# Four wide gate pieces of the unrouted tiles made at the second half's first slots

## What was changed

The gate and up matmuls of wide pieces 0 to 3 are issued ahead of slots 0 (pieces 0 and 1), 1 and 2 of half 1, in banks 4 to 7. ScalarE's silu and VectorE's product with up are made there too, and the product is kept in a part of the buffer of gathered rows that is not filled yet. The product with the shares and the w2 matmul of these pieces stand at the head of the last stage. VectorE's weights 10 to 15 move from ahead of slot 0 into slots 0 to 2. The routed tiles' work between pieces moves by some pieces.

```diff
+        EARLY, EARLY_AT = 4, [(0, 1), (2,), (3,)]
+        early = [yk[1][:, TH[1] - 3:, :, :].rearrange("p j k c -> p (j k c)")[:, e * WIDE[0]:(e + 1) * WIDE[0]] for e in range(EARLY)]
...
         def gates_of(e):
+            if e < EARLY:
+                return bank[4 + e % 2][:, 0:WIDE[0]], bank[6 + e % 2][:, 0:WIDE[0]]
...
 # ScalarE
+            def gate_piece(e):
+                i, here = place(e)
+                act.wait_ge(d_gu, 2 * e + 1 + e // PIECES)
+                ge(act, d_act, free_for(e))
+                act.activation(silu_e[i][:, here], gates_of(e)[0], ACT.Silu).then_inc(d_silu, 1)
...
+                    for e in EARLY_AT[t] if h and t < 3 else ():
+                        gate_piece(e)
                     slot(h, t, t % BODY, stages(t))
...
-                if e < TH[0]:
-                    weighted(e // GT, e % GT)
+                if EARLY <= e < EARLY + TH[0]:
+                    weighted((e - EARLY) // GT, (e - EARLY) % GT)
...
-                if e == 19:
+                if e == 23:
                     root_last(0)
...
-                if e == 38:
+                if e == 42:
                     root_last(1)
                     root_last(2)
...
-                if e in (44, 45):
-                    weighted(6, e - 44)
...
-            for e in range(HALVES * PIECES):
...
+            for e in range(EARLY, HALVES * PIECES):
+                gate_piece(e)
                 between(e)
             act.preload_act_table(ACT.Sqrt)
+            for j in range(by_act(6)):
+                weighted(6, j)
             turned_back(1)
...
 # VectorE
+            def early_piece(e):
+                i, here = place(e)
+                dve.wait_ge(d_silu, e + 1)
+                dve.wait_ge(d_gu, 2 * e + 2)
+                dve.tensor_tensor(early[e], silu_e[i][:, here], gates_of(e)[1], ALU.mult).then_inc(d_act, 1)
...
-                if e == 40:
+                if e == 43:
                     inverse_last(1)
-                if e == 41:
+                if e == 44:
                     inverse_last(2)
                     norm_d(0)
-                if e == 42:
+                if e == 45:
                     add_d(0)
-                if 42 <= e < 46:
-                    weigh_in_6(e - 42)
-                if e == 45:
-                    add_last(4)
-                if e == 46:
-                    add_last(5)
-                if e == 47:
-                    two_sums(6, by_act(6))
+                if 45 <= e < 48:
+                    weigh_in_6(e - 45)
...
+            for e in range(EARLY):
+                dve.wait_ge(d_share, e // 3 + 1)
+                dve.tensor_tensor(early[e], early[e], share_place(e), ALU.mult).then_inc(d_in, 1)
+            for e in range(EARLY, HALVES * PIECES):
...
+            weigh_in_6(3)
+            add_last(4)
+            add_last(5)
+            two_sums(6, by_act(6))
...
 # TensorE
+            def early_gates(e):
+                at, tokens = piece_at(e)
+                ge(pe, d_act, free_for(e))
+                pe.matmul(gates_of(e)[0], w1s[:, at], xd[:, tokens], start=True, stop=True).then_inc(d_gu, 1)
+                if e == 0:
+                    wait_apart(pe, b_yc[0], most[0] * BODY + 3 * BODY)
+                pe.matmul(gates_of(e)[1], w3s[:, at], xd[:, tokens], start=True, stop=True).then_inc(d_gu, 1)
...
-                    if h and t == 3:
-                        wait_apart(pe, b_yc[0], most[0] * BODY + 3 * BODY)
+                    for e in EARLY_AT[t] if h and t < 3 else ():
+                        early_gates(e)
+                    if h and t in (2, 3):
+                        pe.wait_ge(d_silu, t + 1)
+                    if h and t in (3, 4):
+                        pe.wait_ge(d_act, t)
                     slot(h, t, t // BODY, t % BODY, stages(t))
...
+            for q in range(2):
+                shares_of(q).then_inc(d_share, 1)
+            for e in range(EARLY, HALVES * PIECES + DEEP - 1):
                 if e < HALVES * PIECES:
                     gate_pieces(e)
-                if 0 < e <= PIECES:
+                if e == EARLY:
+                    pe.wait_ge(s_w2p, 16 * QUAD)
+                    out_piece(0)
+                    out_piece(1)
+                    pe.wait_ge(d_in, EARLY)
+                    shares_of(2)
+                if e == EARLY + 1:
+                    out_piece(2)
+                    out_piece(3)
+                if EARLY < e <= PIECES:
                     out_piece(e - 1)
```

More of the change, by code:

```diff
@@ L208, in sandwich_kernel @@
         s_three, s_fourth = sem("s_three"), sem("s_fourth")
-        a_first, c_sum, c_ve, c_std, c_rstd, c_shift, a_last, c_fin = (sem(n) for n in (
-            "a_first", "c_sum", "c_ve", "c_std", "c_rstd", "c_shift", "a_last", "c_fin"))
+        a_first, c_sum, c_ve, c_std, c_rstd, a_last, c_fin = (sem(n) for n in (
+            "a_first", "c_sum", "c_ve", "c_std", "c_rstd", "a_last", "c_fin"))
         d_gu, d_silu, d_act, d_in, d_y, v_comb = (sem(n) for n in ("d_gu", "d_silu", "d_act", "d_in", "d_y", "v_comb"))
-        d_turn, v_share = sem("d_turn"), sem("v_share")
+        d_turn, v_share, d_share = sem("d_turn"), sem("v_share"), sem("d_share")
         s_out = sem("s_out")
@@ L725, in norm_last @@
             def norm_last(g, n, pair):
-                act.wait_ge(c_shift, n + 1)
+                act.wait_ge(c_rstd, 2 * n + 2)
                 end = min(2 * pair + 2, routed(g))
@@ L736, in between @@
             def between(e):
-                if e < TH[0]:
-                    weighted(e // GT, e % GT)
-                if 15 <= e < 19:
-                    weighted(GH, e - 15)
-                if e == 19:
-                    root_last(0)
[L744 to L748, removed]
+                if EARLY <= e < EARLY + TH[0]:
+                    weighted((e - EARLY) // GT, (e - EARLY) % GT)
+                if 19 <= e < 23:
+                    weighted(GH, e - 19)
+                if e == 23:
+                    root_last(0)
+                if e in (24, 26, 27):
+                    norm_last(e - 24 - e // 26, 0, 0)
+                    norm_last(e - 24 - e // 26, 0, 1)
                 if e == 25:
                     turned_back(0)
-                if e in (27, 29, 31, 33):
-                    weighted(5, (e - 27) // 2)
-                if e == 38:
+                if e == 28:
+                    norm_last(3, 0, 0)
+                if e in (31, 33, 35, 37):
+                    weighted(5, (e - 31) // 2)
+                if e == 42:
                     root_last(1)
                     root_last(2)
-                if 40 <= e < 44:
-                    norm_last(4 + (e - 40) // 2, 1, e % 2)
-                if e in (44, 45):
-                    weighted(6, e - 44)
+                if 44 <= e < 48:
+                    norm_last(4 + (e - 44) // 2, 1, e % 2)
             def turned_back(n):
@@ L1260, in aside @@
                 if h:
+                    if t < 3:
+                        weights(2 * t + 10)
+                        weights(2 * t + 11)
                     if t < 6:
@@ L1305, in aside @@
                         weights(t - 15 + (t - 16) // 4)
+            def early_piece(e):
[3 more added lines that the diff above has]
+                dve.tensor_tensor(early[e], silu_e[i][:, here], gates_of(e)[1], ALU.mult).then_inc(d_act, 1)
             for h in range(HALVES):
-                if h:
-                    for n in range(10, 16):
-                        weights(n)
                 for t in range(FIXED[h]):
+                    for e in EARLY_AT[t] if h and t < 3 else ():
+                        early_piece(e)
                     if h == 0 and t == 20:
@@ L1346, in inverse_last @@
                 dve.reciprocal(rstd3[:, at], std3[:, at]).then_inc(c_rstd, 1)
-                dve.wait_ge(c_rstd, n + 1)
-                shift(shift3[:, at], mv3[:, at, :], rstd3[:, at]).then_inc(c_shift, 1)
+                dve.wait_ge(c_rstd, 2 * n + 1)
+                shift(shift3[:, at], mv3[:, at, :], rstd3[:, at]).then_inc(c_rstd, 1)
             def add_last(g):
@@ L1379, in between @@
             def between(e):
[L1381 to L1386, removed]
+                if EARLY + 4 <= e < EARLY + 16:
+                    sums((e - EARLY) // 4 - 1, (e - EARLY) % 4)
+                if e in (20, 21):
+                    sums(3, 2 * e - 40)
+                    sums(3, 2 * e - 39)
+                if e == 24:
                     inverse_last(0)
-                if 19 <= e < 23:
-                    sums(4, e - 19)
                 if 23 <= e < 27:
-                    add_last(e - 23)
-                if e == 29:
+                    sums(4, e - 23)
+                if 27 <= e < 31:
+                    add_last(e - 27)
+                if e == 31:
                     stats_d(0)
-                if e == 30:
+                if e == 32:
                     spread_d(0)
-                if 34 <= e < 38:
-                    sums(5, e - 34)
```

(65 more changed lines are left out.)

## The program it belongs to

```python
# E = 32 experts, K = 4 per token, H = 128 channels, I = 96 inner
router_logits = x @ gate_w.T
scores = sigmoid(router_logits)
_, topk_ids = top_k(scores + e_bias, K)
topk_w = scores at topk_ids; topk_w /= sum(topk_w)
combine = zeros(T, E).at[token, topk_ids].add(topk_w)
g = einsum('th,ehi->tei', x, w1)
u = einsum('th,ehi->tei', x, w3)
a = silu(g) * u * combine[:, :, None]
out = einsum('tei,eih->th', a, w2)
x = x + layernorm(out)
```

## Where the time went without the edit

| | |
|---|---|
| time, median of 3 runs | 343.05 us (342.06 to 344.37) |
| the profiled execution | 341.64 us, span 339.9 us |
| TensorE busy | 273.1 us (80%) |
| VectorE busy | 251.8 us (74%) |
| ScalarE busy | 215.5 us (63%) |
| GpSimd busy | 235.2 us (69%) |
| mean granted clock of TensorE | 0.898 |

### Its profile

One profiled execution on the slowest core, in us unless ns is written; L12 is line 12 of the kernel. 1 busy time (PEld: TensorE's weight loads), 2 busy tenths in 40 slices (PEclk: granted clock), 3 DMA queues, 4 the chain that ended last, 5 costly groups with the idle time before them and its releaser, 6 DMA issues.

```text
span 339.9 us, 6533 instructions
## 1 busy us (share of the span) xinstructions
PE 273.1 (80%) x1489; PEld 218.5 (64%) x1490; DVE 251.8 (74%) x952; ACT 215.5 (63%) x562; POOL 235.2 (69%) x273
## 2 busy tenths in 40 slices
PE   4665575674464989999978999999999999999950
PEld 2233243452343878898867989888776776899720
DVE  3789687787976578795465979744569987977796
ACT  6939779888815545555533556555588678865752
POOL 4397777767777777777745777777777777777500
PEclk9976789876755999999995999999999999999985
DMA  4999999961113456677645999886511211422222
GB/s 111 326 306 286 278 281 277 302 173 47 48 49 115 134 168 198 200 210 211 188 141 162 228 263 282 224 217 179 151 49 46 53 49 46 128 76 54 68 66 63
DMA packets 83999, 54.81 MB, mean 161 GB/s; under 512 B 8032, under 2 KB 80512, under 8 KB 83968
## 3 DMA queue, kind: packets, MB, share of 16 engines
q1 hardware_dynamic: 57472, 30.85, 33.4%
q0 software_dynamic: 6912, 14.17, 14.7%
q10 hardware_dynamic: 19584, 9.44, 9.7%
HBM read 25.07 MB, written 29.36 MB: 160 GB/s over the span
## 4 chain that ended last, share of the span: by engine, by line
PE 43%; POOL 22%; DVE 11%; issue 10%; ACT 8%; DMA 4%; SPq 1%; POOLq 0%; ACTq 0%; DVEq 0%
POOL xs_dram L433 22%; PE bank L1793 7%; PE bank L1804 7%; PE bank L1798 7%; PE bank L1724 7%; PE bank L1760 4%; PE bank L1719 3%; DMA xb<-xs_dram 2%; PE bank L1741 2%; PE bank L1568 2%; DVE st L786 1%; DVE hT L946 1%; DMA wi_raw<-in_L_attn_Wi_dram 1%; ACT ti_tr L505 1%; PE bank L1561 1%
## 5 line engine op out<-in xcount | busy, mean ns | idle before, releaser
L442 POOL DMA_INDIRECT yk<-ys_dram,row_ys x108 | 106.6, 987 | 39.0 <-issue 26.7
L433 POOL DMA_INDIRECT xs_dram<-xn_all,row_xs x108 | 108.1, 1001 | 35.9 <-issue 32.3
L1724 PE MATMUL bank<-w,xbT 128*128 x288 | 61.6, 338 | 0.0
L681 ACT COPY xbT<-bank 128x256 f32<-128x256 f32 x72 | 26.9, 373 | 37.0 <-PE bank L1719 35.6
L1192 DVE TENSOR_TENSOR act_a<-silu,bank 128x192 f32<-128x192 f32 x72 | 25.3, 351 | 31.2 <-ACT silu L684 29.0
L1724 PEld LDWEIGHTS bank<-w,xbT 128*128 128x128 f32 x288 | 47.1, 197 | 0.2
L1760 PE MATMUL bank<-w2s,aT 96*128 x288 | 45.6, 281 | 0.1
L1719 PE MATMUL bank<-ident,xb 128*128 128x128 f32 x144 | 30.5, 289 | 10.6 <-DMA xb<-xs_dram 10.5
L1760 PEld LDWEIGHTS bank<-w2s,aT 96*128 96x128 f32 x288 | 37.7, 191 | 1.9 <-issue 1.4
L1804 PE MATMUL bank<-at_at,xn_all 128*128 128x384 f32 (+1 forms) x96 | 34.9, 446 | 3.4 <-DVE at_at L1457 3.3
L684 ACT ACTIVATE silu<-bank 128x192 f32<-128x192 f32 x72 | 23.9, 332 | 20.2 <-PE bank L1724 19.2
(11 more groups left out here) (225 smaller groups left out, 509.1 us busy)
## 6 DMA issues: line engine op xcount, KB each, us to landing
xb<-xs_dram SPq DMA_DIRECT2D x144, 64.0 KB
ys_dram<-yb ACTq DMA_DIRECT2D x72, 128.0 KB
xs_dram<-zeros SPq DMA_DIRECT2D x2, 2048.0 KB, 10.3
ys_dram<-zeros SPq DMA_DIRECT2D x1, 2816.0 KB, 13.7
ys_dram<-zeros SPq DMA_DIRECT2D x1, 2560.0 KB
x_sb<-in_L_attn_x_dram SPq DMA_DIRECT2D x8, 256.0 KB, 5.2
xs_dram<-xn_all,row_xs POOLq DMA_INDIRECT x108
yk<-ys_dram,row_ys POOLq DMA_INDIRECT x108, 2.5
```

The lines of the kernel that those rows point to most:

```text
L433: pool.indirect_dma_start(out=xs[h], out_offset=bass.IndirectOffsetOnAxis(ap=row_xs[:, j, k:k + 1], axis=0), in_=xn2_all[:, j, :], in_offs ...
L442: pool.indirect_dma_start(out=yk[h][:, j - h * TP, k, :], out_offset=None, in_=ys[h], in_offset=bass.IndirectOffsetOnAxis(ap=row_ys[:, j, ...
L681: act.copy(xbT[:, p, :, :].rearrange("c b t -> c (b t)"), ps_xbT[p][:, 0:2 * P]).then_inc(b_xc[h], 1)
L1724: ins = pe.matmul(ps_gu[o][:, b * 2 * I:(b + 1) * 2 * I].rearrange("t (w a i) -> t w a i", w=2, a=1), xbT[:, o, b, :], w13[:, :, bass.ds(e ...
```

## On the chip

New time over old: 0.9907, so faster.

| | before | after |
|---|---|---|
| time, median | 344.41 us (20 runs) | 341.40 us (20 runs) |
| span of the profiled execution | 339.9 us | 337.7 us |
| mean granted clock of TensorE | 0.898 | 0.894 |

The ratio is 0.9907, 95% interval 0.9883 to 0.9932: 3.2 us faster, between 2.3 and 4.0. The ratio leaves out the few runs of each kernel that lay over 1.5% above its fastest, which is why the medians of all runs differ by a little less, 3.0 us.

What follows compares the result with a forecast made beforehand. TensorE was taken to pace the last stage, with VectorE going without a pause from 318.8 us. Terms -5.2 + 0.3 + 1.4 = -3.5 us, from 343.05, gave 339.5 us, range 336.8 to 343.6.

Steps and rivals of the forecast that it cites:

- Eight matmuls at 0.65 us, -5.2 us: Last stage, paced by TensorE: taking out gate and up of four wide pieces saves 8 x 0.65 = 5.2 us.
- The start of half 1 costs only 0.3 us, because the clock stays up: Start of half 1: added matmuls keep TensorE busy, so its clock stays at 1.00 from 180 to 185; net cost 0.3 us.
- the clock's worth: Start of half 1: the 5 us at half clock from 180 to 185 would need about 2.5 us less at 1.00.
- The first half of the early gates is free, the second half is paid for in the slots, 2.6 us: Half 1: 2.6 us ahead of slot 0 fit about 2.8 us idle; 2.6 us ahead of slots 1 and 2 are added.
- VectorE's work now begins three narrow pieces later and swallows 1.4 us: End of the last stage: three pieces are 3.9 us by TensorE, 2.5 us of VectorE's own, so some 1.4 us go.
- The way to the slower side: Slots: clock falls, added gates take 5.2 us, waits stack up, VectorE's tail swallows the rest; 345 us. Slower by over 1%: 0.11.

## Review

### Why the prediction was right

The main cause of the 3.2 us: eight wide matmuls (gate and up of four pieces) left the wide part of the last stage, which TensorE paces with hardly a pause. That part fell from 48.2 to 42.0 us. With the order of the routed tiles' work changed and no gate moved it took 47.4 us, so the gates alone are worth 5.4 us there. At their new place, where TensorE had waited for rows and then run at half clock, they cost nothing that can be measured; the new order gave 1.8 us back, most of it at the end.

- **Eight matmuls at 0.65 us, -5.2 us.** Right: 5.4 us. In the wide part TensorE's busy time was nearly its whole length (before 47.67 of 48.16 us, after 42.02 of 42.02 us), which is why nothing of the sum was lost there.
- **The start of half 1 costs only 0.3 us, because the clock stays up.** Right in kind. The w2 matmuls issued in slot 4 came 11.16 us after half 0's slots, before 11.13 us, though 5.2 us of matmuls had been put in. The granted clock from 180 to 185 us was 1.00 (2.4 GHz) instead of 0.50 (1.2 GHz). That the clock and not the moved work did this was shown by filling the idle time with twelve useless transposes: slot 4 came 2.2 us earlier, and the kernel became 0.49% (1.7 us) faster. The forecast put the clock's worth at 2.5 us. Its own terms, 2.6 us added and 2.5 us won, give 0.1 us and not 0.3; it names no source for the difference. It counted the 5 us from 180 to 185 us; TensorE's work at half clock lasted 5.9 us, from 179.4 to 185.3 us, for which the same rule gives 3.0 us. Of that 2.2 us came: with the transposes TensorE spent 1.3 us waiting for rows. The Trainium skill, "TensorE: Matmul & The Clock Gate", Part 1, says of this clock that "the default state is throttled, and activity releases the throttle", and in the section on oscillation that a wait for a DMA between short bursts of matmuls brings the low clock back. The traces here agree: in the kernel before TensorE waited for rows for 1.66 and 0.97 us between 176.4 and 179.4 us, its clock fell within that time, and it came back at about 185.3 us, after TensorE had worked without a pause from 179.4.
- **The first half of the early gates is free, the second half is paid for in the slots, 2.6 us.** Both mis-sized. With pieces 0 and 1 alone slot 4 came 9.72 us after half 0's slots, 1.44 us earlier than with four: pieces 2 and 3 cost 1.4 us, because they close 1.3 us of short gaps on TensorE. The first pair was not free: slot 4 came 0.8 us later than with the transposes. Over half of that is a wait of TensorE for VectorE's product in slot 4, 0.48 us with two pieces and 0.58 us with four:

```profile
188.97 0.42 PE L1775 MATMUL bank<-ident,act_a 128*96 128x128 f32 x2 [0.58 <-DVE act_a L1203]
```

  ScalarE's silu for this product was done at 187.2 us, but VectorE came to it only at 188.57 us, from a row of operations for the tokens' weights; part of these stood in the idle time in the kernel before and were moved into the slots by the change. With the transposes, where they stay in the idle time, no such wait is in slot 4. No run moved the weights back alone, so this cause is read from the trace and not shown by a run. So the start adds up as 0.8 + 1.4 - 2.2 = 0.0 us, where the forecast had 0 + 2.6 - 2.5: that its total came out is in part luck, as the errors cancel.
- **VectorE's work now begins three narrow pieces later and swallows 1.4 us.** Right in kind; the size is near only because two errors offset each other. The part after TensorE's last gate and the narrow part together grew by 2.6 us, not 1.4, and the wide part gained 0.8 us from the new order, which the sum does not have. The later order alone, with no gate moved, made the last stage 1.8 us longer by the trace (wide part -0.8, narrow part +0.3, after TensorE's last gate +2.3) and the kernel 0.43% (1.5 us) slower. What the forecast did not see is how little a better order would bring: with the order at the end put back, the part after the last gate was 2.3 us shorter and the narrow part 1.6 us longer, and the time relative to the kernel before moved by less than the runs can tell (ratio 0.9900 against 0.9907).
- **The way to the slower side**, the clock falling all the same and the new waits on ScalarE and VectorE stacking up, didn't come: the clock held, and the wait of 0.58 us just shown is the only one on ScalarE or VectorE over 0.5 us in the slots.

The sum was -3.5 us. The stages behind the end of half 0's slots say -4.1 us, the times -3.2 us (2.3 to 4.0). The time itself, 341.40 us, is 1.9 us above the forecast 339.5; 1.4 us of that is the kernel before, which took 344.41 us over 20 runs where the forecast had started from 343.05. What is not settled is the slots' share: by the same instructions they took 66.2 us in one profile and 68.5 us in another, and TensorE's longest wait in the slower one, 1.08 us, is for a load of rows.

### What to carry to other kernels

Look for the stretches where the pacing engine idles between two stages and put work of a later stage there, if it needs no data that is still to come. Such work may do more than use the idle time: here it also kept up a clock that the idle time had let fall. Test this first with dummy work, which costs one line. When the work between the pieces is rearranged for it, weigh that order by itself: here it cost 1.8 us against the 5.4 us won, and putting it back at the end alone, with the gates moved, made the last stage only 0.7 us shorter.

### What the runs showed of the hardware

- In the kernel before TensorE waited for 1.66 and 0.97 us with a single transpose between them, and the granted clock fell to 0.50 before the second wait was over. By the means of the 5 us stretches (0.85 from 175 to 180, 0.50 from 180 to 185, 0.97 in the line below) it was low for some 6.8 us:

```profile
185.00:190.00 5.00, 5.00 (x40) 4.89 (x39) 4.31 (x16) 2.67 (x10) 3.78 (x5) 0.97 0.81 197
```

  In the kernel with the order changed and no gate moved the waits were 1.79 and 0.61 us, and the clock was down (0.92 on the mean of 179 to 180 us, then 0.50) when the first of them ended at 179.94 us: there it fell within a single wait. Filled with transposes, or with gate matmuls, the same place kept 1.00 in all four profiles. Several small waits for rows that came after the transposes (0.2 to 0.5 us each, between 181 and 184 us) left it at 1.00.
- A change between ScalarE's silu and square root tables took 1.28 us each way in the trace. In the changed kernel two such loads began at 285.90 and 287.51 us, and the chain of waits leads back to them, over normalisations on ScalarE, from a wait of TensorE of 1.17 us. First the chain (start, length, what), then the wait:

```profile
285.90 1.28 ACT L737
287.19 0.31 ACT std L737
287.51 1.28 ACT L685
288.81 0.39 ACT xnT L685
...
293.37 0.70 PE L1838 MATMUL bank<-at_at,xn_all 128*128 128x256 f32 x2 [1.17 <-DVE at_at L1472]
```

  The Trainium skill, "ScalarE: Activation LUTs", "What ACT_TABLE_LOAD costs", gives about 1,283 ns for the load itself and about 1,380 ns for a drain beside it, 2.66 us in all. The trace agrees on the load, 1.28 us, and shows no drain: the activation before each load ends, and the one after it begins, within 0.02 us of it.
- Identical instructions up to the end of half 0's slots took from 176.4 to 180.2 us in six profiles, as much as the whole effect. The effect could be told by stages only from a mark behind that part.
